# Attention masks moved from TensorE products to VectorE additions and GpSimd selections

**Profile.** The page is one execution under the profiler, slowest core; times in us unless marked ns, Lnnn a source line. Parts: engine busy times, 40 slices in busy tenths (PEclk is TensorE's granted clock), DMA queues, the critical chain, the costliest instruction groups (busy, mean ns, idle before and its releaser), DMA issues. The chain is left out here.

```text
span 2779.3 us, 38911 instructions
## 1 busy us (share of the span) xinstructions
PE 2366.7 (85%) x11944; PEld 1499.4 (54%) x11944; DVE 1633.3 (59%) x2853; ACT 1423.3 (51%) x2143; POOL 1525.7 (55%) x1307
## 2 busy tenths in 40 slices
PE   6879788978979776984798989987599999999996
PEld 2333333333433324882354545444379999999995
DVE  2989898988999893563545555552233333333337
ACT  4656574847566533761355454645235444444442
POOL 2888797888888794751222222221335555555553
PEclk9999998999999898995899999998789999999998
DMA  5030302113030301002344443340100000000001
GB/s 217 10 130 2 129 31 99 61 70 130 0 129 2 121 1 63 31 0 62 69 90 67 74 78 68 63 66 18 21 8 15 8 15 15 8 15 8 15 1 60
DMA packets 53795, 143.77 MB, mean 52 GB/s; under 512 B 24544, under 2 KB 25184, under 8 KB 45088
## 3 DMA queue, kind: packets, MB, share of 16 engines
q1 hardware_dynamic: 44640, 129.15, 14.6%
q0 software_dynamic: 4608, 12.59, 3.3%
q10 hardware_dynamic: 4416, 0.53, 0.2%
HBM read 119.82 MB, written 17.56 MB: 49 GB/s over the span
## 5 line engine op out<-in xcount | busy, mean ns | idle before, releaser
L365 PE MATMUL P<-m_g,ident 128*128 128x512 f32 x1024 | 522.0, 644 | 140.6 <-DVE m_g L663 139.0
L586 POOL TENSOR_TENSOR m_dbu<-m_u,m_bc 128x512 f32<-128x512 f32 x512 | 637.2, 1274 | 4.5 <-POOL m_u L580 3.9
L1958 POOL TENSOR_TENSOR e_h_lo<-e_hT,e_h_hi 128x512 fp32r<-128x512 f32 x256 | 331.9, 1298 | 349.4 <-ACT e_h_hi L1921 342.1
L492 ACT ACTIVATE P<-m_z,a_neg 128x512 f32<-128x512 f32 x512 | 336.3, 683 | 340.7 <-DVE m_g L663 187.3
L2054 DVE SCALAR_TENSOR_TENSOR XN<-P,e_cw,XN 128x256 f32 x480 | 210.4, 480 | 463.1 <-PE P L1855 463.1
L365 PEld LDWEIGHTS P<-m_g,ident 128*128 128x128 f32 x1024 | 191.1, 199 | 445.4 <-DVE m_g L663 254.9
L1918 ACT ACTIVATE e_hT<-P,e_b 128x512 f32<-128x512 f32 x256 | 176.3, 688 | 372.5 <-PE P L1839 370.2
L1436 ACT ACTIVATE a_pT<-P 128x512 f32<-128x512 f32 (+1 forms) x416 | 222.7, 562 | 201.7 <-PE P L1353 69.2
L1625 DVE TENSOR_REDUCE a_mx<-P 128x1 f32<-128x512 f32 (+3 forms) x384 | 196.6, 552 | 194.0 <-PE P L1322 101.5
L1850 PE MATMUL P<-e_w_hi,e_h_hi 128*128 128x256 f32 x1024 | 267.0, 282 | 0.0
L1851 PE MATMUL P<-e_w_lo,e_h_hi 128*128 128x256 f32 x1024 | 266.4, 281 | 0.0
(11 more groups left out here) (248 smaller groups left out, 4212.8 us busy)
## 6 DMA issues: line engine op xcount, KB each, us to landing
m_bc<-bc_scratch SPq DMA_DIRECT2D x64, 1024.0 KB, 6.7
a_scratch<-a_parts SPq DMA_DIRECT2D x16, 768.0 KB, 3.4
a_qs<-a_scratch SPq DMA_DIRECT2D x96, 128.0 KB, 5.3
a_ks<-a_scratch POOLq DMA_DIRECT2D x96, 128.0 KB, 5.3
e_w_raw<-in_e_w SPq DMA_DIRECT2D x16, 512.0 KB, 3.6
m_xT<-in_x_feat SPq DMA_DIRECT2D x8, 512.0 KB, 8.7
XN<-in_x_tok SPq DMA_DIRECT2D x1, 4096.0 KB, 29.0
f_x_chunk<-XN SPq DMA_DIRECT2D x8, 512.0 KB, 3.0
```

Of the source, the lines that this page charges most:

```text
L365: nc.tensor.matmul(P[:, Y[dt % 2], :], ident[:, :], g[:, r, :], start=(q == 0 and r == 0), stop=(q == 3 and r == 3)).then_inc(summed, 1)
L492: nc.scalar.activation(P[:, r, :], delta[half][:, dt, :], ACT.Exp, scale=a_neg[:, dt, q * 4 + r:q * 4 + r + 1]).then_inc(dA_ready, 1)
L586: nc.gpsimd.tensor_tensor(dbu[:, r, :], du[half][:, dt, :], bc[:, q * 4 + r, :], ALU.mult).then_inc(dbu_ready, 1)
L1958: nc.gpsimd.tensor_tensor(h_lo[par][:, m, :], hT[par][:, m, :], h_hi[par][:, m, :], ALU.subtract).then_inc(h_lo_ready, 1)
```

**Starting point.**

- median of three runs: 2776.96 us
- profiled execution, its span: 2781.4 us, 2779.3 us
- busy over the span: PE, DVE, ACT, POOL: 85%, 59%, 51%, 55%
- 1400 to 1900 us (attention): PE busy in each 100 us: 90.45, 86.85, 85.60, 91.84, 88.47 us
- the same, DVE: 51.91, 49.30, 54.45, 51.65, 52.37 us
- the same, POOL: 27.50, 22.91, 25.70, 24.03, 23.61 us
- granted TensorE clock there: 0.97 to 1.00
- mask products, lines 1322, 1329, 1353 and 1359: 256 each

**Reference program.**

```python
causal = j <= i
local = causal & (j >= i - WINDOW)          # WINDOW = 64
def attend(qh, kh, vh, mask):               # 16 heads of 16; 8 are global (causal), 8 local
    scores = jnp.einsum('bhsd,bhtd->bhst', qh, kh)
    scores = jnp.where(mask, scores, NEG_INF)
    w = jax.nn.softmax(scores, axis=-1)
    return jnp.einsum('bhst,bhtd->bhsd', w, vh)
```

**Change tried.** The first scores get no mask product; VectorE adds the mask while it takes the maximum, in one operation that writes the sum back to PSUM, and a local unit is two such operations instead of one reduction. The second scores get no mask product either; after the four exponentials of a step GpSimd writes zeros where the mask forbids, four heads at a time, and `values` waits for that. A local step takes four selections, a global step none, one or two. The last local step of a pass has exponentials of 320 columns, not 384.

```diff
+    def selects(T):
+        b, p, n = step_at(T)
+        if GLOBAL[p]:
+            return [(col, 128, True) for j, chunk, col in EXP_GLOBAL[n] if queries(j, chunk)[0] == j * 128]
+        last = 128 if n < QT // 2 - 1 else 64
+        return [(0, 128, True), (WIN, 128, False), (192, 128, True), (192 + WIN, last, False)]
...
 def scores1 (local)
-                            nc.tensor.matmul(P[:, bank, col:col + 192], eye[:, :], mask[:, 2 if t == 0 else 1, :],
-                                             start=True, stop=False)
...
 def scores2 (local)
-                        nc.tensor.matmul(P[:, bank, at:at + 192], eye[:, :], mask[:, 4, :], start=True, stop=False)
...
 def values
-                pe.wait_ge(p_ready, 4 * T + 4)
+                if selects(T):
+                    pe.wait_ge(p_masked, masked_steps(T + 1))
+                else:
+                    pe.wait_ge(p_ready, 4 * T + 4)
...
 def exponential
-                count = CH if GLOBAL[p] else 384
+                count = CH if GLOBAL[p] else 384 if n < QT // 2 - 1 else 320
...
+            def mask_step(T):
+                pool.wait_ge(p_ready, 4 * T + 4)
+                done = masked_steps(T)
+                for col, width, causal_side in selects(T):
+                    here = pT[T % 2][:, 0:4, col:col + width]
+                    if not causal_side:
+                        pool.wait_ge(p_masked, done)
+                    sign = 1 if causal_side else -1
+                    nc.gpsimd.affine_select(here, here, [[0, 4], [sign, width]], ALU.is_ge, 0.0, base=0,
+                                            channel_multiplier=-sign).then_inc(p_masked, 1)
+                    done = done + 1
...
 GpSimd's loop over the ticks
+                if step_at(T) and selects(T):
+                    mask_step(T)
...
 def maxima (global, then local)
-                        nc.vector.tensor_reduce(dst, P[:, bank, 0:keys], axis=AX.X, op=ALU.max).then_inc(max_done, 1)
+                        if first + keys == (t + 1) * 128:
+                            nc.vector.tensor_tensor_reduce(P[:, bank, 0:keys], P[:, bank, 0:keys], causal[:, CH - keys:CH],
+                                                           1.0, LOWEST, ALU.add, ALU.max, dst).then_inc(max_done, 1)
+                        else:
+                            nc.vector.tensor_reduce(dst, P[:, bank, 0:keys], axis=AX.X, op=ALU.max).then_inc(max_done, 1)
...
-                        nc.vector.tensor_reduce(mx[Q % 2][:, h, 2 * n:2 * n + 2],
-                                                P[:, bank, 0:384].rearrange("p (a k) -> p a k", a=2),
-                                                axis=AX.X, op=ALU.max).then_inc(max_done, 1)
+                        for t in (2 * n, 2 * n + 1):
+                            cut = WIN if t == 0 else 0
+                            at_col = (t % 2) * 192 + cut
+                            scores = P[:, bank, at_col:at_col + 192 - cut]
+                            last = nc.vector.tensor_tensor_reduce(scores, scores, mask[:, 1, cut:192], 1.0, LOWEST,
+                                                                  ALU.add, ALU.max, mx[Q % 2][:, h, t:t + 1])
+                        last.then_inc(max_done, 1)
```

More of the change, by code:

```diff
@@ L1025, in attn_phase @@
     WIN = 64
+    LOWEST = -3.0e38
     RING = 3
@@ L1106, in step_at, with masked_steps @@
         return (T // TICKS,) + SEQUENCE[T % TICKS] if 0 <= T < LAST else None
+    def selects(T):
[4 more added lines that the diff above has]
+        return [(0, 128, True), (WIN, 128, False), (192, 128, True), (192 + WIN, last, False)]
+    def masked_steps(T):
+        return sum(len(selects(t)) for t in range(T))
     def ended_at(T):
@@ L1137, in attn_phase @@
         eye = sb("a_eye", [128, 128], BF16)
+        causal = sb("a_causal", [128, CH], BF16)
         zeros = sb("a_zeros", [128, CH], BF16)
@@ L1182, in attn_phase @@
         p_ready = sem("a_p_ready")
+        p_masked = sem("a_p_masked")
         pv_done = sem("a_pv_done")
@@ L1251, in _ @@
             pe.wait_ge(const_pool, 1)
-            pe.wait_ge(mask_ready, 2)
+            pe.wait_ge(mask_ready, 3)
             def side_bank(job):
@@ L1317, in scores1 @@
                         t, first, keys = MAX_GLOBAL[n]
-                        diagonal = first + keys == (t + 1) * 128
                         last = nc.tensor.matmul(P[:, bank, 0:keys], q[0:ROWS, h, t * 128:(t + 1) * 128],
[L1320 to L1323, removed]
+                                                k[0:ROWS, h, first:first + keys], start=True, stop=True)
                     else:
@@ L1328, in scores1 @@
                             cut = WIN if t == 0 else 0
-                            nc.tensor.matmul(P[:, bank, col:col + 192], eye[:, :], mask[:, 2 if t == 0 else 1, :],
-                                             start=True, stop=False)
                             last = nc.tensor.matmul(P[:, bank, col + cut:col + 192], q[0:ROWS, h, t * 128:(t + 1) * 128],
                                                     k[0:ROWS, h, t * 128 - WIN + cut:(t + 1) * 128],
-                                                    start=False, stop=True)
+                                                    start=True, stop=True)
                     last.then_inc(s1_ready, 1)
@@ L1348, in scores2 @@
                         first, count = queries(j, chunk)
-                        diagonal = first == j * 128
                         last = nc.tensor.matmul(P[:, bank, col:col + count], k[0:ROWS + 3, h, j * 128:(j + 1) * 128],
[L1351 to L1354, removed]
+                                                q[0:ROWS + 3, h, first:first + count], start=True, stop=True)
                 else:
@@ L1358, in scores2 @@
                         at = (j % 2) * 192
-                        nc.tensor.matmul(P[:, bank, at:at + 192], eye[:, :], mask[:, 4, :], start=True, stop=False)
                         last = nc.tensor.matmul(P[:, bank, at:at + count], k[0:ROWS + 3, h, j * 128:(j + 1) * 128],
-                                                q[0:ROWS + 3, h, j * 128:j * 128 + count], start=False, stop=True)
+                                                q[0:ROWS + 3, h, j * 128:j * 128 + count], start=True, stop=True)
                 last.then_inc(s2_ready, 1)
@@ L1423, in _ @@
             nc.scalar.copy(eye[:, :], ident[:, :]).then_inc(mask_ready, 1)
-            act.wait_ge(mask_ready, 2)
+            nc.scalar.copy(causal[:, CH - 128:CH], mask_in[:, 0, 0:128]).then_inc(mask_ready, 1)
+            act.wait_ge(mask_ready, 3)
             act.wait_ge(const_dve, 4)
@@ L1599, in _ @@
             last.then_inc(const_dve, 1)
+            nc.vector.memset(causal[:, 0:CH - 128], 0.0)
             nc.vector.memset(zeros[:, :], 0.0).then_inc(const_dve, 1)
@@ L1604, in _ @@
             dve.wait_ge(lns.half, 1)
+            dve.wait_ge(mask_ready, 3)
             def remainder(Q, half):
```

**Effect.** The kernel needs nearly the same time, 0.27% more.

The kernel takes 2788.68 us after the change (median of 20 runs, 2776.98 to 2795.77) against 2778.53 us before (20 runs beside them, 2773.14 to 2787.86). The ratio is 1.0027, 95% interval 1.0016 to 1.0038: slower by 7.5 us (0.0027 x 2778.5). The profiled run is one of the shorter ones (2783.1 us), so its trace says where time goes rather than how much is lost.

The account below looks back on a forecast made before the run. TensorE was taken to set the attention's pace, with waits for VectorE's maxima. -50 us on TensorE, +25 us on VectorE and +55 us on GpSimd gave +30 us: 2805 us, range 2745 to 2870 us.

Parts of the forecast that it names:

- +55 us on GpSimd: Local steps of the attention: four selections in a row, 4.6 us in a 3.6 us step; 32 such steps grow, 55 us.
- -50 us on TensorE, after the part that VectorE hid: Attention: 1,024 mask products leave TensorE, 72 us at most, less where VectorE already holds it up; 50 us saved.
- +25 us on VectorE: Maxima of the first scores: local pairs add 32 us, diagonal reductions 18 us; half meets TensorE's waits, 25 us counted.
- the other side: GpSimd's selections: at only 0.6 us each they fit into the step, about 2750 us; faster by over 0.2%: 0.33.

**Why the prediction had the direction and not the size.**

The forecast was +30 us net (2805 us, somewhat slower); measured is +7.5 us. The kind of mechanism was the right one: work leaves TensorE, waits for VectorE and GpSimd take its place, and the substitutes cost more than the products did. All three terms of the sum were too large.

**The main cause of the outcome: the products on TensorE were worth only about 15 us, and the substitutes cost more.** With all masking left out and nothing put in its place the kernel is only 15.3 us faster than before (ratio 0.9945). The selections on GpSimd cost 14.7 us in the changed kernel (removing them alone takes the ratio from 1.0027 to 0.9974), VectorE's longer operations another 8.1 us (from 0.9945 to 0.9974 without selections). 14.7 + 8.1 - 15.3 = 7.5 us is the measured loss; the three are steps of one chain of runs and add up by construction, each uncertain by 4 to 5 us. A second split agrees: with all products put back to add zeros, both substitutes cost 19.4 us at unchanged work on TensorE, and the products are worth 11.9 us.

**The steps that failed.** What carried the forecast above the measured time was the price of GpSimd, +55 us, where 10 to 15 us were measured. The saving on TensorE, -50 us, failed nearly as far the other way and hid most of that.

- **"+55 us on GpSimd" was too much; it measured 10 to 15 us.** The prediction let four selections in a row set the pace of a local step: 4.6 us of GpSimd's work in a step of 3.6 us. Both lengths were off. The selection was priced by a subtraction with two inputs, 1.156 us for 512 columns; it took 0.634 us, so four take 2.5 us. And the 32 local steps of the kernel before took 5.5 us in the mean, from 2.1 to 8.5 us (from the end of a step's fourth exponential to the end of the next step's); only three were shorter than 2.5 us. What remains of the price is in the local steps: with their selections replaced by products again the kernel was 9.2 us faster than after the change. It is partly latency: the weight loads of the values waited 32.6 us for GpSimd in all, in 21 places.
- **"-50 us on TensorE, after the part that VectorE hid" was too much as well; it measured 12 to 15 us.** The spacing of starts gave 72 us of work and the prediction took off only 22 us for what was hidden. With all masks gone, TensorE's busy time in the attention fell by 51 us (509.7 to 458.8 us), but 34 us of that became idle time. Part of it is the wait for VectorE: for the first scores the products waited 42.1 us for it, against 29.9 us before (their weight loads 127.0 and 79.7 us). In a global step of that trace, six reductions follow one another on VectorE with two PSUM banks between the engines; a product that is taken out there lets TensorE arrive earlier at the same wait. Halving the columns of these reductions, with every mask product kept, made the kernel 41.7 us faster. But with that wait relieved the products were still worth only 21.7 us, not clearly more than 15.3 us, so VectorE is not the whole reason. In one local step of the run without masks the output projection waited 1.22 us for the one bank of the side jobs, and the step was 0.21 us shorter for eight products less. Where the rest of the idle time lies was not isolated.
- **"+25 us on VectorE" was too much; it measured 8 to 14 us.** A pair for a local unit was put at 0.8 us. The two operations are 0.392 us each with a read-out of 0.140 us, but they overlap: in a row their starts stand 0.32 us apart, so a pair costs about 0.63 us against 0.553 us for the reduction before. VectorE's busy time between 1250 and 1950 us rose by 20 us (335.6 to 355.8 us), where the prediction had 32 + 18 = 50 us.
- **The right sign is partly luck.** The saving was about 35 us too large and the price of the substitutes about 57 us too large, so the sum was 22 us too high but had the right sign. The prediction named the other side itself, a selection of only 0.6 us, and expected a faster kernel of 2750 us from it; that selection is what came, and the kernel was slower, because the saving was not there.
- **What the prediction did not see: TensorE's clock.** The granted clock between 1400 and 1900 us fell from 0.98 to 0.94 when TensorE had less work and more to wait for. The loss is there without that fall: putting all products back as additions of zeros restored 0.98, and the kernel was 19.4 us slower than before. But the 12 to 15 us that the products were worth are what is left after the lower clock has taken its share. That share was not measured; it is a rival to the waits for a part of the missing saving, as an estimate at most 15 us with all masks gone (0.98 - 0.95 of 500 us).

**What to carry to other kernels.**

Work that is taken off the busiest engine is worth only what of it stands outside that engine's waits: look at which engine ends the waits in the stretch, and test it by relieving that engine (here 41.7 us for 69 us less of reductions, 15.3 us for 51 us less of TensorE's work). Price an operation that no row shows by one with the same number of inputs, run the sum with the cheap price through as well, and take the length of the step it must fit into from the trace. And ask first whether a mask is needed at all: a softmax's shift may be the maximum over forbidden keys too, and dropping those products alone gave 9.7 us. With GpSimd's selections in the global steps besides it was 13.6 us; the further gain lies within the uncertainty.

**What the runs showed of the hardware.**

- GpSimd's affine selection, one input, took 0.634 us for 512 fp32 columns, where its subtraction with two inputs took 1.155 us. The Trainium skill says the same in kind ("GPSIMD Engine Reference", Engine selection): two-input elementwise work is about twice as slow there as on VectorE, one-input work runs roughly at line rate. The trace agrees: on VectorE a reduction of 512 columns took 0.687 us and an addition of two inputs of 512 columns 0.686 us, so GpSimd's two-input operation took 1.7 times as long.
- VectorE's operation with a reduction result shows as two instructions, the operation and a read of the accumulator of 0.140 us. The Trainium skill states this too ("VectorE: DVE Perf Modes", Two Vector instructions with no wait between them: an operation that also writes out its accumulator is two instructions). In the local units of the trace the next operation starts together with that read, 0.32 us after the one before it, so that the read costs little.
- With less work on TensorE its granted clock was lower. Between 1400 and 1900 us it was busy for 443 us at a mean clock of 0.98 before, 408 us at 0.94 after, 413 us at 0.95 with no masks at all, and 436 us at 0.98 with the products put back as additions of zeros.
